# Graph attention: a group's first chunk of edge sums goes plane by plane, with code of its own

## The edit

`clear` goes. `begin` takes its place within the first chunk of a group's edges: bank by bank it waits for the copy of that bank alone, opens it and does the edges of its planes, for all 4 blocks of the chunk. A group's first turn stands outside the loops, as code of its own (four such copies: group 0, the loop over groups 1 to 6, group 7). The part of banks 0 to 4 that one VectorE instruction read for all five at the end (L724) is now copied with each bank: by ScalarE for banks 0, 2 and 4 and by VectorE for 1 and 3.

```diff
--- before.py
+++ after.py
@@ -581,15 +581,35 @@
                 add_to(slots[3], MK[:, s, XH, k * P:(k + 1) * P], X[:, s, :, XH, 0:HC])
                 return add_to(slots[4], MK[:, s, HEADS, k * P:(k + 1) * P], X[:, s, :, XH, HC:2 * HC])
 
-            def turn(i, kept=None, unit=None, unit_kept=None):
+            def begin(g):
+
+
+                for bank, planes, by_act, by_dve in ((6, (6, 7), 2, 0), (0, (0,), 3, 0), (1, (1,), 0, 2), (2, (2,), 4, 0), (3, (3,), 0, 4),
+                                                     (4, (4,), 5, 0), (5, (5,), 0, 5)):
+                    if by_act:
+                        pe.wait_ge(ev_act, g * 5 + by_act)
+                    if by_dve:
+                        pe.wait_ge(ev_dve, g * 5 + by_dve)
+                    if by_act or by_dve:
+                        pe.sem_inc(waited, 1)
+                    pe.matmul(acc[:, bank, 0:8], ZERO[:], ZERO[:, 0:8], start=True, stop=False, skip_group_check=True)
+                    for k in planes:
+                        for s in range(CHUNK):
+                            mm = edges_of(s, k)
+                return mm
+
+            def turn(i, kept=None, unit=None, unit_kept=None, opens=None):
                 for c in range(2):
 
                     pe.wait_ge(unpacked, i * (2 * PLANES) + PLANES * (c + 1))
                     pe.wait_ge(x_in[c], i * 16 + 16)
                     pe.sem_inc(waited, 1)
-                    for s in range(CHUNK * c, CHUNK * c + CHUNK):
-                        for k in range(PLANES):
-                            mm = edges_of(s, k)
+                    if c == 0 and opens is not None:
+                        mm = begin(opens)
+                    else:
+                        for s in range(CHUNK * c, CHUNK * c + CHUNK):
+                            for k in range(PLANES):
+                                mm = edges_of(s, k)
                     mm.then_inc(edges_done, 1)
                     for s in range(CHUNK * c, CHUNK * c + CHUNK):
                         pe.wait_ge(masks_ready, i * TURN + (s + 1))
@@ -603,27 +623,19 @@
                     if c == 1 and unit is not None:
                         packing.pack_unit(pe, unit_kept, unit)
 
-            def clear(g):
-
-
-                pe.wait_ge(ev_dve, g * 5 + 5)
-                pe.sem_inc(waited, 1)
-                for bank in range(ACC_BANKS):
-                    pe.matmul(acc[:, bank, 0:8], ZERO[:], ZERO[:, 0:8], start=True, stop=False, skip_group_check=True)
-
             pe.sem_inc(masks_free, MASKS)
             pe.wait_ge(zero_set, 1)
-            clear(0)
-            with nc.tensor.Fori(0, PLANES - FIRST_UNITS) as i:
+            turn(0, FIRST_UNITS + 1, FIRST_UNITS, FIRST_UNITS + 2, opens=0)
+            with nc.tensor.Fori(1, PLANES - FIRST_UNITS) as i:
                 turn(i, i * 2 + (FIRST_UNITS + 1), i + FIRST_UNITS, i * 2 + (FIRST_UNITS + 2))
             with nc.tensor.Fori(PLANES - FIRST_UNITS, NB // TURN) as i:
                 turn(i, i + (PLANES + 1))
             with nc.tensor.Fori(1, OCT - 1) as g:
-                clear(g)
-                with nc.tensor.Fori(0, NB // TURN) as j:
+                turn(g * (NB // TURN), g * (NB // TURN) + (PLANES + 1), opens=g)
+                with nc.tensor.Fori(1, NB // TURN) as j:
                     turn(g * (NB // TURN) + j, g * (NB // TURN) + j + (PLANES + 1))
-            clear(OCT - 1)
-            with nc.tensor.Fori(NB // TURN * (OCT - 1), NB // TURN * OCT) as i:
+            turn(NB // TURN * (OCT - 1), opens=OCT - 1)
+            with nc.tensor.Fori(NB // TURN * (OCT - 1) + 1, NB // TURN * OCT) as i:
                 turn(i)
 
         @block.scalar
@@ -648,8 +660,11 @@
                 act.copy(EV[:, 7, AW + SLOTW:PLANEW], acc[:, 6, 2 * AW:2 * AW + 4 * SLOTW]).then_inc(ev_act, 1)
                 for k in (0, 2, 4):
                     act.wait_ge(plane_done, done + k + 3)
-                    act.copy(EV[:, k, :], acc[:, k, 0:PLANEW]).then_inc(ev_act, 1)
-
+                    act.copy(EV[:, k, :], acc[:, k, 0:PLANEW])
+                    act.copy(EV[:, 6, AW + SLOTW * k:AW + SLOTW * k + SLOTW],
+                             acc[:, k, PLANEW:PLANEW + SLOTW]).then_inc(ev_act, 1)
+
+            act.sem_inc(ev_act, 5)
             for g in range(OCT):
                 for n in range(NB):
                     compare(g, n)
@@ -714,21 +729,22 @@
                 done = (g * NB + NB - 1) * (PLANES - 1)
                 if g > 0:
                     dve.wait_ge(ep, (g - 1) * EP + EP + 1)
+
                 for k in (1, 3):
                     dve.wait_ge(plane_done, done + k + 3)
                     dve.tensor_copy(EV[:, k, :], acc[:, k, 0:PLANEW]).then_inc(ev_dve, 1)
+                    dve.tensor_copy(EV[:, 6, AW + SLOTW * k:AW + SLOTW * k + SLOTW],
+                                    acc[:, k, PLANEW:PLANEW + SLOTW]).then_inc(ev_dve, 1)
                 dve.wait_ge(masks_free, MASKS + g * NB + NB)
-                dve.tensor_copy(EV[:, 5, :], acc[:, 5, 0:PLANEW]).then_inc(ev_dve, 1)
+                dve.tensor_copy(EV[:, 5, :], acc[:, 5, 0:PLANEW])
                 dve.tensor_copy(EV[:, 7, AW:AW + SLOTW], acc[:, 5, PLANEW:PLANEW + SLOTW]).then_inc(ev_dve, 1)
-                dve.wait_ge(ev_act, g * 5 + 5)
-                dve.tensor_copy(EV[:, 6, AW:PLANEW].rearrange("p (s x) -> p s x", x=SLOTW),
-                                acc[:, 0:5, PLANEW:PLANEW + SLOTW]).then_inc(ev_dve, 1)
 
             def epilogue(g, i):
 
                 dve.wait_ge(ep, g * EP + (i + 1))
                 if i == 0:
                     dve.wait_ge(ev_dve, g * 5 + 10)
+                    dve.wait_ge(ev_act, g * 5 + 10)
                 elif i == 9:
                     dve.wait_ge(xg_in, g * 16 + 16)
                 edges = EV[:, :, 0:AW].rearrange("p k (h c) -> p k h c", c=HC)
```

## What the kernel has to compute

```python
# x: (8192, 128), adj: (8192, 8192)
h = relu(layernorm(x))
hw = einsum('ni,hid->hnd', h, W)                 # 4 heads of 32 features
s_dst, s_src = hw @ a[:, :32], hw @ a[:, 32:]
energy = leaky_relu(s_src[:, :, None] + s_dst[:, None, :], 0.2)
attention = softmax(where(adj > 0, energy, -9e15), axis=-1)
x = x + concat_heads(attention @ hw)
h = relu(layernorm(x))
for w_self, w_neigh in two_layers:               # second stage, not touched
    h = relu(h @ w_self.T + (adj @ h) @ w_neigh.T)
return x + h
```

## Where the time went without the edit

| | us |
|---|---|
| median of 3 executions (2697.2 to 2703.7) | 2700.97 |
| profiled execution, its time | 2698.69 |
| profiled execution, span of the trace | 2696.9 |
| TensorE matmul busy over the span | 2582.2 (96%) |
| VectorE busy over the span | 2071.7 (77%) |
| ScalarE busy over the span | 1564.3 (58%) |
| between 340 and 1500 us (1160 us of attention): TensorE / VectorE / ScalarE busy | 1141.12 / 1091.48 / 1055.44 |

### One profiled run, no edit

One profiled execution on the slowest core, in us unless ns is written; L12 is line 12 of the kernel. 1 busy time (PEld: TensorE's weight loads), 2 busy tenths in 40 slices (PEclk: granted clock), 3 DMA queues, 4 the chain that ended last, 5 costly groups with the idle time before them and its releaser, 6 DMA issues. The chain is left out here.

```text
span 2696.9 us, 114554 instructions
## 1 busy us (share of the span) xinstructions
PE 2582.2 (96%) x49987; PEld 2067.9 (77%) x49987; DVE 2071.7 (77%) x7417; ACT 1564.3 (58%) x1712; POOL 177.0 (7%) x301
## 2 busy tenths in 40 slices
PE   7599999999999999999999999599999999999999
PEld 7599999999999999999999999354444445444444
DVE  4888899899899899899899899665555545555554
ACT  6688899899899899899899898231000000000000
POOL 2121011001101110011011000000000000000000
PEclk9799999999999999999999999799999999999999
DMA  7898576576567566666576112200000000000000
GB/s 116 223 145 107 88 120 96 88 124 97 90 114 111 82 121 99 93 114 105 81 126 101 52 40 64 91 1 1 1 0 0 0 0 1 8 24 31 0 31 16
DMA packets 83985, 188.85 MB, mean 70 GB/s; under 512 B 9120, under 2 KB 26528, under 8 KB 83872
## 3 DMA queue, kind: packets, MB, share of 16 engines
q0 software_dynamic: 41472, 67.13, 26.3%
q1 hardware_dynamic: 42400, 120.41, 13.5%
HBM read 371.66 MB, written 17.17 MB: 144 GB/s over the span
## 5 line engine op out<-in xcount | busy, mean ns | idle before, releaser
L638 ACT ACTIVATE MK<-SN,TB 128x1024 fp8e5<-128x1024 f32 x1328 | 1388.7, 1142 | 9.3 <-PEq L183 9.3
L566 PE MATMUL acc<-XR,MK 128*128 128x66 f16 x32768 | 1046.1, 195 | 22.7 <-DVE MK L711 15.2
L566 PEld LDWEIGHTS acc<-XR,MK 128*128 128x128 fp8e5 x32768 | 1031.6, 98 | 26.8 <-issue 26.6
L881 PE MATMUL sum<-ED,HS 128*128 128x512 fp8e5 x4096 | 890.2, 379 | 0.7 <-DVE ED L1045 0.7
L1045 DVE TENSOR_SCALAR ED<-PK 128x128 uint16 (+1 forms) x4096 | 464.3, 189 | 412.6 <-PE sum L881 412.5
L881 PEld LDWEIGHTS sum<-ED,HS 128*128 128x128 f16 x4096 | 400.8, 98 | 478.9 <-issue 4.3
L705 DVE TENSOR_TENSOR MK<-MK,AU 128x2048 uint16<-128x2048 uint16 x512 | 624.6, 1220 | 54.0 <-ACT MK L638 50.0
L690 DVE TENSOR_SCALAR MK<-SN,NT 128x1024 fp8e5<-128x1024 f32 x720 | 520.6, 748 | 0.0
L566 PE MATMUL acc<-XR,AU 128*128 128x99 f16 x8192 | 402.0, 211 | 5.1 <-issue 1.4
L566 PEld LDWEIGHTS acc<-XR,AU 128*128 128x128 fp8e5 x8192 | 386.2, 99 | 10.5 <-issue 9.4
L1029 ACT ACTIVATE OT<-sum,SC 128x512 f32<-128x512 f32 x16 | 9.7, 690 | 360.8 <-PE sum L881 360.8
(11 more groups left out here) (127 smaller groups left out, 680.9 us busy)
## 6 DMA issues: line engine op xcount, KB each, us to landing
XR<-xs SPq DMA_DIRECT2D x128, 528.0 KB, 3.7
CA<-in_adj POOLq DMA_DIRECT2D x224, 256.0 KB, 10.2
SN<-srow SPq DMA_DIRECT2D x8, 2048.0 KB, 14.5
xs<-X SPq DMA_DIRECT2D x8, 1056.0 KB, 10.1
CB<-in_adj POOLq DMA_DIRECT2D x56, 128.0 KB, 8.1
PK<-in_x SPq DMA_DIRECT2D x8, 512.0 KB, 6.1
XG<-in_x SPq DMA_DIRECT2D x8, 512.0 KB, 5.3
x<-XG SPq DMA_DIRECT2D x8, 512.0 KB, 5.7
```

The costliest lines, as they stand in the source:

```text
L566: return pe.matmul(acc[:, bank, col:col + rhs.free_size()], lhs, rhs, start=False, stop=False, skip_group_check=True)
L638: c = act.activation(MK[:, n % MASKS, h, :], SN[:, g % 2, h, :], ACT.Relu, bias=TB[:, n, h:h + 1], scale=BIG, saturate=False)
L881: mm = pe.matmul(acc[m][:], HS[:, n, part, :], edges, start=(opens and n == 0 and part == 0), stop=(n == NB - 1 and part == 1), skip_group ...
```

## On the chip

Change in run time: +2.9%.

The changed kernel takes 2779.75 us (median, 2775.21 to 2785.14) against 2700.52 us before in the same comparison: a ratio of 1.0292, 95% interval [1.0272, 1.0312], so 2.9% or 79 us slower. The prediction was 2700.5 us with a range of 2692 to 2708 us.

The account below looks back on a forecast made before the run. The prediction took VectorE to set the pace behind each group boundary. VectorE's gain of about 1 us and one or two us for extra code were to cancel, giving 2700.5 us, no measurable change, range 2692 to 2708 us.

Parts of the forecast that it names:

- The step that TensorE's wait of 1.42 us at a boundary mostly goes: At group boundaries, TensorE's wait for VectorE's last copy, 9.9 us over seven boundaries, mostly goes because edges begin at once.
- The step that VectorE paces the first blocks, so that TensorE loses again what it wins: Behind each boundary VectorE works without a gap, so TensorE loses its early gain at mask waits, 1.3 us before.
- The step that VectorE itself wins 0.12 us per boundary: VectorE's copies at a boundary: 0.40 us removed, 2 x 0.14 added; about 1 us won over the stage.
- The step that the extra code costs one or two us, once, in the first group, because later loops show no such gaps: Group 0's separate first turn may bring back some first-pass gaps, one or two us, cancelling VectorE's gain.
- the way to a slower end: New first-turn code costs the first group's 7.2 us of gaps again, nothing won at boundaries: about 2708 us.

## Looking back

### Why the prediction was wrong

The main cause of the 79 us: a group's first turn as code of its own, followed by the loop over the other seven, makes two long bodies that TensorE runs in turn, and their instructions no longer stay loaded. In each of groups 2 to 6 both are fetched again: 65 instruction packets between 549 and 1446 us, where the kernel before had none between 405 and 1500 us. Most of the cost shows as gaps of TensorE that no semaphore ends (gaps without a releaser). With that one edit made to the kernel before, and nothing else of the change, it took 2784.22 us (1.0299 [1.0282, 1.0316]) against 2779.75 us for the full change, with the same 129 instruction packets instead of 48. With all of the change but that edit it took 2701.56 us (0.9995 [0.9985, 1.0004]) and 47 packets.

Point by point:

- **The step that TensorE's wait of 1.42 us at a boundary mostly goes.** The wait for VectorE's last copy did go, from 9.9 us over seven boundaries to 0.2 us for ScalarE's. But at five of the seven the outer loop jumps back to the first turn's code, and there TensorE stands 3.81 to 4.85 us without anything to release it. Only groups 1 and 7, whose first turns are reached straight on, start within 0.22 us.
- **The step that VectorE paces the first blocks, so that TensorE loses again what it wins.** This held at the two boundaries that have no such gap. These are the lines of the one into group 7, the last group. The kernel before, TensorE's waits there:

```profile
1509.58 0.32 PE L612 MATMUL acc<-ZERO 128*128 128x8 f16 x7 [1.42 <-DVE EV L724]
1517.30 2.15 PE L566 MATMUL acc<-XR,MK 128*128 128x66 f16 x64 [0.22 <-DVE MK L711]
1519.97 2.14 PE L566 MATMUL acc<-XR,MK 128*128 128x66 f16 x64 [0.53 <-DVE MK L711]
...
1605.16 2.15 PE L566 MATMUL acc<-XR,MK 128*128 128x66 f16 x64 [0.51 <-DVE MK L711]
```

  The changed kernel, the same group; the first line is where the first bank is opened, with no wait ahead of it:

```profile
1588.97 0.17 PE L595 MATMUL acc<-ZERO 128*128 128x8 f16 x1
...
1593.03 4.28 PE L566 MATMUL acc<-XR,MK 128*128 128x66 f16 x128 [0.78 <-DVE MK L726]
1598.08 2.15 PE L566 MATMUL acc<-XR,MK 128*128 128x66 f16 x64 [0.78 <-DVE MK L726]
1600.76 2.14 PE L566 MATMUL acc<-XR,MK 128*128 128x66 f16 x64 [0.53 <-DVE MK L726]
...
1685.94 2.15 PE L566 MATMUL acc<-XR,MK 128*128 128x66 f16 x64 [0.51 <-DVE MK L726]
```

  From the end of group 6 (1509.58 - 1.42 = 1508.16 before) to the last of these waits it is 97.00 us before and 1685.94 - 1588.97 = 96.97 us after. TensorE starts 1.42 us earlier, waits 0.78 us for the first mask where it had none to wait for, and 0.78 for 0.22 us at the third. The gain is gone by the fourth block. At the boundary into group 1, from the end of group 0 to the wait for the fourth block's mask, it is 11.75 us both before and after.
- **The step that VectorE itself wins 0.12 us per boundary.** From TensorE's last matmul of a group to VectorE's first mask operation of the next it was 1.19 us (720.51 to 721.70) before and is 1.05 us (756.23 to 757.28) after: 0.14 us. The size was right, and too small to see in the time.
- **The step that the extra code costs one or two us, once, in the first group, because later loops show no such gaps.** This is the step that failed. Gaps without a releaser rose from 8.4 to 87.5 us. The term was sized from code that runs through once and then loops in place: the kernel before has one long body for each loop, and its body stays loaded from pass to pass, so its trace could show a first pass, but not what two bodies in one outer loop do. The cost comes in every group, not once: 17 us more in group 0 (from 215.1 to 232.3 us, counted to TensorE's last matmul of the group), about 6 us in group 1, 10.6 to 12.1 us in each of groups 2 to 6, none in group 7. The packets say the same: 13 in each of groups 2 to 6, and 16 more elsewhere, which is about what the new copies of the first turn take once (an estimate of 17: 2133 matmuls with as many weight loads in three copies, not four as the description of the change has it, at 126 of each to a packet, the run between two gaps below). Even the way to a slower end, one more first pass at 7.2 us, was a tenth of what happened.

The Trainium skill, "Runtime: NRT & Kernel Launch", section "Instruction fetch mechanics", says that an engine's instruction memory is refilled in blocks of 16 KiB, or 256 instructions, ahead of a straight run, and that a taken branch to a block that isn't there has to wait for it; it names 2048 instructions for TensorE. The traces agree on the block: 16.3 KB per extra packet, and behind several gaps 126 matmuls run before the next one (4.08 us, then 1.85 us of gap at 816.93 us), which with their 126 weight loads is about one block. They agree on the jump: 3.81 to 4.85 us at the five jumps back, none at the two boundaries reached straight on. By its figure of 2048 the two bodies, each at least 704 matmuls with 704 weight loads, would be at least 2816 instructions (an estimate) and not fit together. That is as seen: both were fetched again in each of groups 2 to 6.

The same section says that the fetch is mostly hidden in straight code. In the attention stage here that holds for new code only in group 7, which has no adjacency loads; in groups 0 to 6 straight code has gaps of up to 3.3 us. With the adjacency loads cut to an eighth in both kernels (the masks then come from old data, the engines' work stays), the change cost 42.5 us instead of 79 us.

What stays open: what the bank-by-bank opening would bring by itself in a body that stays loaded. The one run made for it, with the opening behind a branch in the one loop body, took 3115.38 us, as the body of groups 1 to 6 was itself fetched again, with 216 packets. The boundaries into groups 1 and 7 of the changed kernel say that it is nothing or nearly so. Open too is why that body did not stay loaded: in the same run a longer one, of 839 matmuls against 775, did.

### What to carry to other kernels

Before a part of a long TensorE loop is given code of its own, count the instructions that the enclosing loop then runs through: one body that loops in place may stay loaded, while two that alternate may be fetched in every pass of the outer loop, as here. The count is a warning and no bound: a body of 839 matmuls stayed loaded and one of 775 did not. The price shows as gaps without a releaser and as packets on the instruction queue. Such a price can't be read from a trace in which only one body loops. And a wait is worth removing only as far as the next engine behind it has room: look at the first waits after it, as they give back what it takes.

### What the runs showed of the hardware

- Whether a loop body's code stays loaded was not a matter of its length alone. With the bank-by-bank opening behind a branch, the body of groups 1 to 6 has 775 matmuls and took 216 instruction packets between 364 and 1872 us. In the same kernel the first loop of group 0, with the same branch and 839 matmuls, took none between 145 and 256 us. With only the seven opening matmuls behind a branch, 711 in the body, groups 1 to 6 took none between 390 and 1500 us, and the kernel took 2716.18 instead of 3115.38 us. What sets the loop of 775 apart (it alone stands inside an outer loop) was not tested.
- The Trainium skill names 2048 instructions for TensorE in the section above. With as many weight loads the bodies of 775 and of 839 matmuls are 1550 and 1678 instructions (an estimate from the kernel's text), both below it, and only the longer one stayed loaded, so body length below that figure was no safe bound here; the measurement decides.
- A gap of code can cost more than its length. TensorE's busy time rose by 18.8 us with the same matmuls. In the changed kernel TensorE's granted clock behind two such gaps, and in group 7 without one:

```profile
core 0: us, PE busy (x) PEld busy (x) DVE busy (x) ACT busy (x) POOL busy (x), PEclk, DMA share, GB/s
756.10:760.20 4.10, 0.15 (x6) 0.05 (x3) 4.10 (x9) 4.10 (x8) 0.00 (x0) 0.76 0.86 182
760.20:765.40 5.20, 5.20 (x71) 5.20 (x72) 5.17 (x10) 5.20 (x6) 0.00 (x0) 0.53 0.01 3
...
784.30:790.70 6.40, 6.31 (x149) 6.19 (x150) 6.40 (x11) 6.40 (x7) 0.00 (x0) 0.73 0.67 69
...
```

```profile
1588.90:1592.10 3.20, 3.18 (x73) 3.15 (x71) 3.20 (x7) 3.20 (x7) 0.00 (x0) 1.00 0.55 169
```

  After 3.95 us of standing still the opening and the edges of a chunk, 71 matmuls, ran at a mean granted clock of 0.53, mostly the lower level (1.2 of 2.4 GHz), and took 5.20 us; in group 7 the same work at 1.00 took 3.20 us. So at that boundary the gap costs about 2 us more than the gap itself, against a boundary without one. The kernel before pays some of this too: behind its wait of 1.42 us the same edges ran at 0.63 and took 4.63 us at 919 us, and at 1.00 in 3.09 us at 722 us.
- A kernel whose TensorE works 96% of the time still gained 0.5% (0.9952 [0.9934, 0.9970]) when its adjacency loads were cut to an eighth. Between the profiled executions, 2696.9 and 2689.0 us long, 6.7 us of the 7.9 us are waits of TensorE: 2.6 us less ahead of the attention stage's first matmul, 2.5 us less of gaps without a releaser, 1.6 us less for masks. How the loads cause each was not tested.
